# A two-layer graph network on Trainium2: messages made once per chunk into a ring in SBUF, summed over blocks

## The edit

The message is made once for each of the 196 chunks and written to one of 32 slots of a ring in SBUF (64 KB a partition). The split into high and low part and the sum still run once for each of the 220 blocks, and read the slot of the block's chunk, whose number is loaded into a register. All stages run in one loop of a new form, whose body holds 32 steps: step u does the stages of chunk u and those of block u, each with its lag, and stages stop at their own count. Gathers and edge loads go by chunk, so a second table of sources by chunk is made ahead of the loop. To make room, buffers that are used only ahead of the loop share their space with the ring, and VectorE waits ahead of the loop until two groups of stores from them are out.

The diff, cut to its core:

```diff
 ROWS = BATCH * HEADS
 KEEP = 2 * BATCH
 BROWS = 2
+MSGS = 32
+LATE = WINDOWS - 1
 
...
@@ -93,49 +95,52 @@
         l0 = ExitStack()
...
+                b2_sb = sb(pro, "b2_sb", [2 * SHARES, HID], f32)
+            msg = sb(l0, "msg", [P, MSGS, 2 * HID], f32)
...
@@ -296,6 +301,25 @@
             for u in range(max(lag for _, lag in stages)):
                 step(rounds, u)
 
+        def chunks_and_blocks(engine, stages):
+
+
+
+            def step(k, u):
+                for stage, lag, count in stages:
+                    if isinstance(k, int) and not 0 <= MSGS * k + u - lag < count:
+                        continue
+                    stage(k + (u - lag) // MSGS, (u - lag) % MSGS)
+
+            rounds = CHUNKS // MSGS
+            for u in range(MSGS):
+                step(0, u)
+            with engine.Fori(1, rounds) as k:
+                for u in range(MSGS):
+                    step(k, u)
+            for u in range(max(count + lag for _, lag, count in stages) - rounds * MSGS):
+                step(rounds, u)
...
@@ -341,14 +365,13 @@
             pipeline(sp, [(store_rows, 0)], WPAD, 2)
 
             def load_edges(k, q):
-                b = SLOTS * k + q
-                after(sp, ea_lo_done, b - SLOTS + 1)
-                c = sp.value_load(chunk_i[0:1, ds(b, 1)], min_val=0, max_val=CHUNKS - 1)
+                c, slot = MSGS * k + q, q % SLOTS
+                after(sp, ea_lo_done, c - SLOTS + 1)
                 chunk = ea[ds(c, 1), :, :].rearrange("o d e -> (o d) e")
                 for half in range(2):
-                    sp.dma_start(ea_in[half * EDGE_DIM:(half + 1) * EDGE_DIM, q, :], chunk).then_inc(ea_arrived[q], 16)
-
-            pipeline(sp, [(load_edges, 0)], BLOCKS, SLOTS)
...
+            chunks_and_blocks(sp, [(load_edges, 0, CHUNKS)])
 
 
...
-                    g.tensor_copy(idx[:, half, :, :], src_col[:, ds(b, SLOTS), :]).then_inc(idx_done, 1)
+                    g.tensor_copy(idx[:, half, :, :], src_chunk[:, ds(b, SLOTS), :]).then_inc(idx_done, 1)
...
-            with pool.Fori(0, (BLOCKS - SLOTS) // (2 * SLOTS)) as k:
+            with pool.Fori(0, (CHUNKS - SLOTS) // (2 * SLOTS)) as k:
...
             def high_message(k, q):
-                b = SLOTS * k + q
-                act.wait_ge(msg_done, b + 1)
+                b = MSGS * k + q
+                m = act.value_load(slot_i[0:1, ds(b, 1)], min_val=0, max_val=MSGS - 1)
+                act.wait_ge(msg_done, min(b, CHUNKS - 1) + 1 if isinstance(b, int) else b + 1)
                 after(act, sum_ready, b - 1)
-                s.copy(msg_hi[:, q % 2, :, :].rearrange("p i f -> p (i f)"), msg[:, q % 2, :]).then_inc(msg_hi_done, 1)
+                s.copy(msg_hi[:, q % 2, :, :].rearrange("p i f -> p (i f)"), msg[:, ds(m, 1), :].rearrange("p o f -> p (o f)")).then_inc(msg_hi_done, 1)
...
-            pipeline(act, [(split_edges, 0), (one_hot, 4), (distances, 3), (relu_inner, 2), (high_message, 4), (gates, 3)], BLOCKS, SLOTS)
+            chunks_and_blocks(act, [(split_edges, 0, CHUNKS), (one_hot, 4, BLOCKS), (distances, 3, BLOCKS), (relu_inner, 2, CHUNKS),
+                                    (high_message, 4, BLOCKS), (gates, 3, CHUNKS)])
...
@@ -771,7 +796,8 @@
                 step(v.tensor_scalar(chosen[:, c, :], iota_b[:], first_b[:, c:c + 1], None, ALU.is_ge))
             v.tensor_tensor(chosen[:], chosen[:], passed[:], ALU.subtract).then_inc(sel_ready, 1)
             dve.wait_ge(rows_ready, 1)
-            v.tensor_scalar(chunk_i[:], bank[0][0:1, 0:BLOCKS], float(CHUNKS - 1), None, ALU.min)
+            step(v.tensor_scalar(slot_i[:], bank[0][0:1, 0:BLOCKS], float(CHUNKS - 1), None, ALU.min))
+            v.tensor_scalar(slot_i[:], slot_i[:], MSGS - 1, None, ALU.bitwise_and)
...
+            v.tensor_copy(src_chunk[:].rearrange("p c i -> p i c"), bank[6][:, 0:2 * CHUNKS].rearrange("p (i c) -> p i c", i=2))
...
             def message(k, q):
-                b = SLOTS * k + q
-                dve.wait_ge(core_ready, b + 1)
-                dve.wait_ge(gate_done, b + 1)
-                after(dve, msg_lo_done, b - 1)
-                v.tensor_tensor(msg[:, q % 2, :], bank[4 + q % 2][:], gate[:, q % 2, :], ALU.mult).then_inc(msg_done, 1)
+                c = MSGS * k + q
+                dve.wait_ge(core_ready, c + 1)
+                dve.wait_ge(gate_done, c + 1)
+
+                after(dve, msg_lo_done, c - MSGS + LATE + 1)
+                v.tensor_tensor(msg[:, q, :], bank[4 + q % 2][:], gate[:, q % 2, :], ALU.mult).then_inc(msg_done, 1)
 
             def low_message(k, q):
-                b = SLOTS * k + q
+                b = MSGS * k + q
+                m = dve.value_load(slot_i[0:1, ds(b, 1)], min_val=0, max_val=MSGS - 1)
                 dve.wait_ge(msg_hi_done, b + 1)
-                v.tensor_tensor(msg_lo[:, q % 2, :, :].rearrange("p i f -> p (i f)"), msg[:, q % 2, :],
+                v.tensor_tensor(msg_lo[:, q % 2, :, :].rearrange("p i f -> p (i f)"), msg[:, ds(m, 1), :].rearrange("p o f -> p (o f)"),
                                 msg_hi[:, q % 2, :, :].rearrange("p i f -> p (i f)"), ALU.subtract).then_inc(msg_lo_done, 1)
 
             def add_sums(k, q):
-                b = SLOTS * k + q
+                b = MSGS * k + q
                 w = dve.value_load(win_i[0:1, ds(b, 1)], min_val=0, max_val=WINDOWS - 1)
                 dve.wait_ge(sum_ready, b + 1)
                 after(dve, sum_added, b)
                 rows = hs[:, ds(w, 1), :].rearrange("p o f -> p (o f)")
                 v.tensor_tensor(rows, rows, bank[6 + q % 2][:, 0:HID], ALU.add).then_inc(sum_added, 1)
 
-            pipeline(dve, [(message, 3), (low_relu, 2), (add_gate, 2), (low_edges, 0), (low_message, 3), (add_sums, 4)],
-                     BLOCKS, SLOTS)
+            dve.wait_ge(steps_out, 2 * HEADS * 16)
+            dve.wait_ge(row_out, 32)
+            chunks_and_blocks(dve, [(message, 3, CHUNKS), (low_relu, 2, CHUNKS), (add_gate, 2, CHUNKS), (low_edges, 0, CHUNKS),
+                                    (low_message, 3, BLOCKS), (add_sums, 4, BLOCKS)])
...
+            for i in range(2):
+                for c in range(2):
+                    at = i * CHUNKS + c * HALF_C
+                    mm(bank[6][:, at:at + HALF_C], nat_f[:, 0, c, i * P:(i + 1) * P], ident[0:HALF_C, 0:HALF_C], True, True)
...
-                b = SLOTS * k + q
-                pe.wait_ge(gath_in[q], 32 * (k + 1))
-
-
-                pe.wait_ge(ea_lo_done, b + 1)
+                c, slot = MSGS * k + q, q % SLOTS
+                pe.wait_ge(gath_in[slot], 32 * ((MSGS // SLOTS) * k + q // SLOTS + 1))
+
+
+                pe.wait_ge(ea_lo_done, c + 1)
...
             def sum_messages(k, q):
-                b = SLOTS * k + q
+                b = MSGS * k + q
                 pe.wait_ge(msg_lo_done, b + 1)
                 pe.wait_ge(hot_done, b + 1)
...
-            pipeline(pe, [(edge_inputs, 0), (sum_messages, 3), (core, 1)], BLOCKS, SLOTS)
+            chunks_and_blocks(pe, [(edge_inputs, 0, CHUNKS), (sum_messages, 3, BLOCKS), (core, 1, CHUNKS)])
```

More of the change, by code:

```diff
@@ L37 @@
 BROWS = 2
+MSGS = 32
+LATE = WINDOWS - 1
 FIRST_COL = HEADS * BATCH - 2
 FAR_APART = 2.0 ** 100
-assert CHUNKS % 2 == 0 and BLOCKS % SLOTS == 0 and BLOCKS % KEEP == 0 and KEEP % BROWS == 0
+assert CHUNKS % 2 == 0 and CHUNKS % (2 * SLOTS) == SLOTS and MSGS % SLOTS == 0 and MSGS > LATE + 4 and BLOCKS % KEEP == 0 and KEEP % BROWS == 0
 def build(nc, x, src, dst, etype, ea, w1, wg, b_cat, w2, b2, ln0, query_col, wqkv, b_qkv, rel, wo, b_o, ln1, out):
@@ L80, in build @@
         rel_col = sb(ctx, "rel_col", [P, BLOCKS, 2], f32)
-        chunk_i = sb(ctx, "chunk_i", [1, BLOCKS], i32)
+        slot_i = sb(ctx, "slot_i", [1, BLOCKS], i32)
         win_i = sb(ctx, "win_i", [1, BLOCKS], i32)
@@ L95, in build @@
             gath = sb(l0, "gath", [P, SLOTS, 2, 2 * HID], f32)
[L96 to L102, removed]
             w_edge_hi = sb(l0, "w_edge_hi", [P, 2 * HID], f32r)
             w_edge_lo = sb(l0, "w_edge_lo", [P, 2 * HID], f32r)
-            w2_sb = sb(l0, "w2_sb", [P, 2, HID], f32)
             w2_hi = sb(l0, "w2_hi", [P, 2, HID], f32r)
             w2_lo = sb(l0, "w2_lo", [P, 2, HID], f32r)
-            b_cat_sb = sb(l0, "b_cat_sb", [P, 2 * HID], f32)
-            b2_sb = sb(l0, "b2_sb", [2 * SHARES, HID], f32)
             b2_parts = sb(l0, "b2_parts", [2 * SHARES, HID], f32r)
-            node_row = sb(l0, "node_row", [P, 2, 2 * HID], f32)
             ea_in = sb(l0, "ea_in", [P, SLOTS, CHUNK], f32)
@@ L117, in build @@
             gate_in = sb(l0, "gate_in", [P, 2, 2 * HID], f32)
-            msg = sb(l0, "msg", [P, 2, 2 * HID], f32)
             msg_hi = sb(l0, "msg_hi", [P, 2, 2, HID], f32r)
@@ L122, in build @@
             hot = sb(l0, "hot", [P, 2, 2, P], f32r)
-            nat_i = sb(l0, "nat_i", [HALF_C, 3, 2, CHUNK], i32)
-            nat_f = sb(l0, "nat_f", [HALF_C, 3, 2, CHUNK], f32)
             ends_i = sb(l0, "ends_i", [HALF_C, 3, 2], i32)
@@ L130, in build @@
```

(111 more changed lines are left out.)

## The computation

```python
h = jnp.maximum(_layernorm(x, axis=-1), 0.0)
# first layer, on h
ei   = jnp.concatenate([h[src], edge_attr], axis=-1)
core = jnp.maximum(ei @ W1 + b1, 0.0) @ W2 + b2
gate = jax.nn.sigmoid(ei @ Wg + bg)
msg  = gate * core
agg  = jax.ops.segment_sum(msg, dst, num_segments=h.shape[0])
x    = x + layernorm(agg + h) * gamma + beta
# second layer: attention of each node over its incoming edges (segment softmax), an output
# projection, a layer norm and a residual
...
```

## The kernel as it stood

| | before |
|---|---|
| median of three runs | 1899.8 us |
| profiled execution: its time, its span | 1893.14 us, 1891.4 us |
| busy share of the span: TensorE, VectorE, ScalarE, GpSimd | 87%, 85%, 55%, 56% |
| granted TensorE clock, mean of the span | 0.958 |
| 300 to 700 us, within the first layer's loop: TensorE, VectorE, ScalarE, GpSimd busy | 400.00, 378.13, 335.44, 245.01 us of 400 |
| granted TensorE clock in that stretch | 1.00 |

### One profiled run, no edit

How to read it: one execution, slowest core, us unless ns; L and a number is a source line. 1 busy time by engine, 2 the same in 40 slices (tenths; PEclk the granted TensorE clock), 3 DMA queues, 4 the chain that set the end, 5 groups by cost and what they waited for, 6 DMA issues and landing times. The chain is left out here.

```text
span 1891.4 us, 45867 instructions
## 1 busy us (share of the span) xinstructions
PE 1648.1 (87%) x11627; PEld 1517.8 (80%) x11627; DVE 1610.5 (85%) x3614; ACT 1048.8 (55%) x2317; POOL 1059.3 (56%) x1077
## 2 busy tenths in 40 slices
PE   6989999999999999996096799988988989889844
PEld 3789999999999999996085688877777878777633
DVE  5579999999999999999874589888988888789888
ACT  1478888888888888885453443333333333333114
POOL 0066666666666666665714666655566666566164
PEclk9989999999999999998598999999999999999978
DMA  4466666666666666662227776766667666667513
GB/s 131 164 189 187 185 184 186 184 187 186 183 187 185 187 185 184 187 185 78 98 101 246 215 212 194 205 182 186 195 184 205 184 189 193 182 190 202 191 51 102
DMA packets 165686, 333.65 MB, mean 176 GB/s; under 512 B 31015, under 2 KB 101384, under 8 KB 165092
## 3 DMA queue, kind: packets, MB, share of 16 engines
q0 software_dynamic: 70400, 231.64, 42.8%
q1 hardware_dynamic: 95204, 101.16, 16.9%
HBM read 307.63 MB, written 25.06 MB: 176 GB/s over the span
## 5 line engine op out<-in xcount | busy, mean ns | idle before, releaser
L453 POOL DMA_INDIRECT gath<-edge_in_tab,idx x440 | 464.4, 1055 | 300.1 <-DVE gate_in L861 228.7
L466 POOL DMA_INDIRECT kept_more<-kv_tab,idx x200 | 209.8, 1049 | 151.0 <-DVE weighted L1026 94.8
L1125 PE MATMUL bank<-w_lo,relu_hi 128*128 128x256 f32 x880 | 249.3, 283 | 0.0
L1125 PE MATMUL bank<-w_hi,relu_lo 128*128 128x256 f32 x880 | 249.3, 283 | 0.0
L1125 PE MATMUL bank<-w_hi,relu_hi 128*128 128x256 f32 x880 | 249.2, 283 | 0.0
L1125 PE MATMUL bank<-weighted,hot 128*128 128x260 f32 x880 | 234.3, 390 | 4.4 <-DVE agg L1057 4.3
L603 ACT ACTIVATE relu_hi<-bank 128x512 fp32r<-128x512 f32 x220 | 131.8, 599 | 141.4 <-PE bank L1125 141.4
L1125 PEld LDWEIGHTS bank<-weighted,hot 128*128 128x128 f32 x880 | 169.3, 194 | 34.3 <-DVE hot L1035 7.4
L1128 PE MATMUL bank<-ident,gath 128*128 128x128 f32 x880 | 168.6, 273 | 23.7 <-DVE ea_parts L848 13.3
L870 DVE TENSOR_TENSOR msg<-bank,gate 128x512 f32<-128x512 f32 x220 | 152.2, 692 | 32.9 <-PE bank L1125 14.7
L466 POOL DMA_INDIRECT hs<-kv_tab,idx x120 | 131.3, 1094 | 74.2 <-DVE weighted L1026 42.4
(11 more groups left out here) (261 smaller groups left out, 5053.9 us busy)
## 6 DMA issues: line engine op xcount, KB each, us to landing
ea_in<-in_ea SPq DMA_DIRECT2D x440, 64.0 KB
block_row<-row_tab SPq DMA_DIRECT2D x440, 64.0 KB
gath<-edge_in_tab,idx POOLq DMA_INDIRECT x440
kv_tab<-qkv_row SPq DMA_DIRECT2D x26, 258.0 KB, 2.4
edge_in_tab<-node_row SPq DMA_DIRECT2D x26, 256.0 KB, 2.0
xs<-in_x SPq DMA_DIRECT2D x1, 3328.0 KB, 13.5
rows_tab<-xs SPq DMA_DIRECT2D x1, 3328.0 KB, 9.3
rows_tab<-hs SPq DMA_DIRECT2D x1, 3328.0 KB, 10.8
```

What stands on the lines that cost most here:

```text
L453: g.indirect_dma_start(gath[:, q, i, :], None, edge_in_tab, bass.IndirectOffsetOnAxis(ap=idx[:, half, q, i:i + 1], axis=0)).then_inc(gath_ ...
L466: g.indirect_dma_start(kept(u, 0, KVW)[:, i, :], None, kv_tab, bass.IndirectOffsetOnAxis(ap=idx1[:, half, u % BATCH, i:i + 1], axis=0)).th ...
L1125: return nc.tensor.matmul(out_, lhsT=lhs, rhs=rhs, start=start, stop=stop)
```

## Forecast, written ahead of the run

The prediction took TensorE and VectorE to be close to the limit in the first layer's edge loop, ScalarE not. Its sum was 1899.8 - 40 (last sums) + 17.5 (jumps) + 2 (ahead of the loop) = 1879 us, range 1857 to 1897.

## Timing with the edit

The edit cost 1.2% of the run time.

The changed kernel takes 1922.03 us (median of 8 runs, 1915.64 to 1932.8) against 1900.74 us for the kernel before in the same comparison (10 runs). The ratio is 1.0123, with a 95% interval of 1.0101 to 1.0144.

A forecast was written before the change was run, and what follows sets the result against it.

The forecast's parts named there:

- the last sums: First layer's edge loop, last 24 steps: only block sums, 1.89 us each by ScalarE's operations instead of 3.54, gaining 40 us.
- the jumps: First-layer loop with its body of 32 blocks: jumps back at 3.5 us each, five rounds costing 17.5 us.
- ahead of the loop: New work before the first layer's edge loop, put at a cost of 2 us.
- the first 196 steps: First layer's edge loop: each still holds one whole chunk and one block sum, so 3.54 us each is expected.
- The rival of the prediction: Register load before each message's low half adds 0.4 us to VectorE: 41 us lost, about 1920 us; slower given 0.09.

## Afterwards

### Why the prediction was wrong

**The main cause.** The first layer's loop body grew from 4 to 32 steps, and the engines then had to wait for instructions at each jump back. With that body alone, put into the kernel before without any ring, the time rose by 32.6 us (1897.98 to 1930.62 us). In the changed kernel four jumps cost about 40 us, 8 to 12.6 us each. That eats the whole gain of the ring. A second cost lies in the second layer, whose code is the same: 20 us in the two profiled executions, and 11 us by the medians, as the ratio to the kernel before fell from 1.0123 to 1.0064 of about 1900 us when the place of that layer's loop was changed. In the terms of the prediction's sum the two profiled executions give 39 us gained at the last sums (40 predicted), 44.3 us lost in the steps, about 40 of them at the jumps (17.5 predicted), 3.6 us lost ahead of the loop (2 predicted) and 20.1 us lost in the second layer (none predicted): 29.0 of the 29.1 us by which their spans differ.

**Right: where the gain is.** The prediction said that the first 196 steps would keep their 3.54 us, and that only the last 24 block sums would be shorter, at 1.89 us each, a gain of 40 us. The steps between the jumps took 3.53 us, with TensorE busy 99.97 us of 100, and 20 of the last sums took 38 us, 1.9 us each; from the traces the gain is 24 x (3.53 - 1.9) = 39 us. That the 1.89 us fits so well is in part luck: it was the sum of ScalarE's operations, but these overlap, and ScalarE was busy for only 31.99 of the 38 us; for 5.6 us it waited for TensorE, whose granted clock was 0.51 there.

**Wrong in size: the jumps.** The prediction put 17.5 us on the jumps back: 3.5 us, the wait of VectorE at a jump of the second layer's loop, for each of five. Five rounds have four jumps, and VectorE's own wait was sized well, 14.9 us in four or 3.7 us each. The step that failed is to take this one wait for the price of the jump, which was about 10 us. TensorE, which has no slack in this loop, pays more. From 160 to 840 us it waited 19.7 us for VectorE in four waits, because the engines come to their jumps one after another: at the first, ScalarE stood 2.55 us, VectorE waited 1.90 us for it and then stood 3.79 us itself, and TensorE waited 4.99 us. Its other waits there come to 6.0 us, 4.4 us of them without a releaser. And while it waited, its granted clock fell from 1.00 to 0.50: at the four jumps it was busy for 26.7 us at the lower clock, with the same kind of matmul at 0.41 instead of 0.28 us. Half of that, 13.3 us, is an estimate of what the lower clock cost. Together this is 39 us, against about 40 us read from the steps.

**What the engines stand for.** In the kernel before, the loop of 4 steps (63 VectorE instructions by the trace) runs from 140 to 890 us without one packet on the instruction queues; the changed one (623) has 125. With a hint at the head of each round that names the jump back, VectorE's four waits there fell from 14.1 to 2.3 us, and the kernel from 1908.26 to 1895.66 us. The Trainium skill, "Runtime: NRT & Kernel Launch", section "Instruction fetch mechanics", says that a taken branch to a target outside the two pages held forces a fetch before execution goes on; the trace agrees, with 3.79 us at such a jump. The same section gives blocks of 16 KiB; here q8's packets are 16 KB (0.85 MB in 52), but q14's are 8 KB (0.60 MB in 73), and for q14 the measured size is the one that counts.

**Missing: what the longer program does to code behind it.** The prediction's sum has no term for the second layer. Its loop of 22 blocks (478 VectorE instructions in a round) does not stay in the engine either and is fetched again each round. How long VectorE stands at its jump depends on where the loop lies. With the loop moved by four slots of the block in which its instructions are fetched, and no other edit, the kernel before went from 1897.37 to 1920.72 us, its waits at the jumps from 24.8 us in eight to 29.5 us in six, its instruction packets from 39 to 43. The change pushed the loop to a place of the second kind (43 packets, waits of 5.1 us). With the loop set back to a place of the first kind the changed kernel took 1908.26 us (39 packets). The waits at the jumps are not all of it: over the whole loop they grew by 11.5 us (24.2 to 35.7 us in seven), and the loop by 20.1 us; the granted clock from 1150 to 1700 us was 0.97 instead of 0.99, and how much that cost was not taken apart. That the further fetch is one that runs past the loop's end and holds up the one for the jump was only read from the order of the packets; which places are bad was not mapped.

**The rival of the prediction did not occur.** It was a register load on VectorE ahead of the low half of each message, thought to cost 0.21 us a step and to bring 1920 us. The time is near that figure, but the steps are not longer. The load is hidden: ahead of the low half VectorE stood without a releaser only once in 680 us, for 2.0 us. Where a further load and an address made of it were put ahead of the message, behind one operation of 0.42 us, the step grew by 0.43 us and the kernel took 1942.14 us; with that load taken out and an address kept it took 1889.27 us (1.0241 and 0.9959 of the kernel before). So the mechanism exists where too little covers the load.

**What the ring is worth.** With a body of 4 and the ring's slot taken from the loop's counter, the kernel took 1889.27 us, 0.4% below the kernel before on the same chip (1896.53 us); VectorE stood 32 us in 640 us of its loop there, ahead of the address in registers. A version that has neither the jumps nor that address was not run.

### What to carry to other kernels

Before a loop body is unrolled to get static addresses, count its instructions on each engine and look at the instruction queues: a body that stays in the engines shows no packets there, and one that doesn't is paid at every jump by each engine in turn, most of all where one engine is busy all the time. Price a jump by what that engine loses, its wait and the time at a lower clock behind it: here about 10 us, where one engine's own wait was 3.7 us. Removing work from a pipeline whose steps still hold the rest gains only in the steps where the slowest engine loses something; here that was the last 24 of 220. When a change makes a stage slower that it did not touch, compare the jumps and the instruction packets of that stage before looking at data traffic, and set the place of a long loop by hand in both kernels before comparing them.

### What the runs showed of the hardware that was not expected

- A place of the same loop four slots further on cost 23 us in 1900 us (1897.37 to 1920.72 us).
- While TensorE stood about 5 us at a jump its granted clock fell from 1.00 to 0.50, and it was busy for 3.4 to 8.9 us at that level before the clock rose again; by the estimate above this is 13.3 us of the 40 us that four jumps cost.
- A second register load on VectorE with an address made of it, only a 0.42 us operation behind the first, cost 0.43 us a step; an address without the load cost 0.17 us (14.82 instead of 14.13 us for four steps). The load ahead of the low half was hidden.
- In both kernels one VectorE operation on SBUF lasts as long as GpSimd's addition of a whole tile (14.2 us), which runs beside it in the first layer's last part; no run moved the addition:

```profile
834.01 14.46 DVE L875 TENSOR_TENSOR ea_parts<-ea_in,ea_parts 64x256 fp32r<-64x256 f32 x1
```

  The same operation takes 0.42 us otherwise. The Trainium skill, "GPSIMD Engine Reference", section 8 "Key points", says that GpSimd shares its SBUF interfaces with VectorE and contends with instructions that have two inputs in SBUF; the trace agrees with this 14.46 us.
